# Own operation orders for the first two and last three iterations of a software-pipelined two-layer attention kernel, and reordered steady iterations

**Profile.** One profiled execution on the slowest core, in us unless ns is written; L12 is line 12 of the kernel. 1 busy time (PEld: TensorE's weight loads), 2 busy tenths in 40 slices (PEclk: granted clock), 3 DMA queues, 4 the chain that ended last, 5 costly groups with the idle time before them and its releaser, 6 DMA issues.

```text
span 1367.8 us, 20709 instructions
## 1 busy us (share of the span) xinstructions
PE 1265.5 (93%) x6896; PEld 592.0 (43%) x6896; DVE 1079.0 (79%) x932; ACT 770.8 (56%) x1377; POOL 787.5 (58%) x391
## 2 busy tenths in 40 slices
PE   2877899999999999999999999999999999999976
PEld 1523344444444444444444444444444444443432
DVE  5355798888888898888888798888889798888543
ACT  1243657565657666565656656565766656565522
POOL 0232747675674757675674757576574757556622
PEclk8588899999999999999999999999999999999988
DMA  7304251625435261625435261635435172534040
GB/s 247 100 11 126 57 142 38 172 77 130 118 89 145 59 165 40 170 79 128 120 86 146 48 172 47 162 87 122 127 77 147 40 181 52 137 88 109 16 109 15
DMA packets 77702, 142.99 MB, mean 105 GB/s; under 512 B 21280, under 2 KB 22816, under 8 KB 77600
## 3 DMA queue, kind: packets, MB, share of 16 engines
q1 hardware_dynamic: 68880, 126.17, 36.8%
q10 hardware_dynamic: 8720, 15.51, 3.6%
HBM read 32.02 MB, written 8.39 MB: 30 GB/s over the span
## 4 chain that ended last, share of the span: by engine, by line
PE 78%; DVE 11%; ACT 4%; issue 3%; DMA 2%; POOL 1%; ACTq 1%; POOLq 0%; DVEq 0%; SPq 0%
PE PX L440 22%; PE PO L383 9%; PE PS L360 9%; PE PX L467 7%; DVE NM L1043 6%; PE PS L372 5%; PE PO L403 4%; PE PX L307 4%; PE PM L331 4%; DVE NM L1036 3%; PE PM L392 2%; PE PM L458 2%; PE PO L406 2%; PE PX L418 2%; PE PM L340 2%
## 5 line engine op out<-in xcount | busy, mean ns | idle before, releaser
L710 ACT ACTIVATE E<-PS,KBIAS 128x512 f32<-128x512 f32 x512 | 339.1, 687 | 255.1 <-PE PS L360 234.4
L440 PE MATMUL PX<-WQKV,XNT 128*128 128x512 f32 x768 | 399.7, 611 | 15.6 <-ACT XNT L827 12.2
L1036 DVE TENSOR_REDUCE NM<-PM 128x4 f32<-128x2048 f32 x128 | 293.3, 2292 | 100.0 <-PE PM L331 97.0
L1282 POOL TENSOR_TENSOR E<-E 128x1024 f32<-128x1024 f32 x112 | 276.4, 2480 | 162.7 <-PE PO L383 141.0
L1312 POOL TENSOR_TENSOR KQLO<-E 128x1024 f32<-128x1024 f32 x64 | 151.6, 2368 | 253.8 <-ACT E L717 253.8
L360 PE MATMUL PS<-B,A 97*128 97x512 f32 x512 | 282.6, 594 | 9.7 <-ACT E L710 6.3
L1294 POOL TENSOR_TENSOR RQK<-RQK,HALF 128x16 f32<-128x16 f32 x64 | 201.3, 3145 | 38.1 <-DVE RQK L1123 34.8
L717 ACT ACTIVATE E<-PS 128x512 f32<-128x512 f32 x256 | 147.2, 597 | 118.0 <-PE PS L372 108.9
L1043 DVE TENSOR_REDUCE NM<-PM 128x8 f32<-128x2048 f32 x64 | 146.7, 2292 | 40.3 <-PE PM L340 40.0
L440 PEld LDWEIGHTS PX<-WQKV,XNT 128*128 128x128 f32 x768 | 132.8, 192 | 90.9 <-issue 64.3
L360 PEld LDWEIGHTS PS<-B,A 97*128 97x128 f32 x512 | 94.5, 194 | 139.3 <-issue 91.2
(11 more groups left out here) (80 smaller groups left out, 1407.4 us busy)
## 6 DMA issues: line engine op xcount, KB each, us to landing
A<-QHI SPq DMA_DIRECT2D x256, 64.0 KB, 2.0
B<-QHI SPq DMA_DIRECT2D x256, 64.0 KB, 2.0
A<-KQHI SPq DMA_DIRECT2D x128, 128.0 KB, 2.4
B<-KQHI SPq DMA_DIRECT2D x128, 128.0 KB, 2.4
XB<-x SPq DMA_DIRECT2D x16, 512.0 KB, 4.0
A<-QLO SPq DMA_DIRECT2D x128, 64.0 KB, 2.0
B<-QLO SPq DMA_DIRECT2D x128, 64.0 KB, 2.0
X<-x ACTq DMA_DIRECT2D x16, 512.0 KB, 4.8
```

Source lines behind the costliest of these rows:

```text
L440: last = mm(PX[:, :], XNT[:, c, t * P:(t + 1) * P], WQKV[:, c, part * DM:(part + 1) * DM], start=(c == 0), stop=(c == 3))
L710: fn(E[:, probs(seg, i, g), h, :], PS[n % 2][:, :], ACT.Exp, bias=KBIAS[:, g, b:b + 1], scale=SCALE).then_inc(exp_done, 1)
L1036: v.tensor_reduce(NM0[:, q, :].rearrange("p (h k) -> p h k", k=KB0)[:, :, kb], PM[:, :, :], axis=AX.X, op=ALU.max, negate=True).then_inc(m ...
L1282: g_.tensor_tensor(running(seg, i)[:, heads_, :], running(seg, i)[:, heads_, :], E[:, probs(seg, i, g), heads_, :], ALU.add).then_inc(done, 1)
```

**Old kernel.**

| | us |
|---|---|
| median of 3 runs (lowest to highest) | 1368.95 (1364.24 to 1370.3) |
| profiled execution, device time | 1369.83 |
| span of its profile | 1367.8 |
| busy in the span: PE / DVE / ACT / POOL | 1265.5 / 1079.0 / 770.8 / 787.5 |
| PE busy in 180 to 260, 260 to 340, 340 to 420 us | 78.56, 78.61, 78.61 of 80 each |
| PE busy in 80 to 120 us, four stretches of 10 | 6.34, 5.42, 4.93, 6.44 |
| PE busy in 1290 to 1320 us, three stretches of 10 | 7.62, 5.61, 8.15 |
| PE busy in 1340 to 1367.8 us, three stretches | 4.99, 6.74, 3.67 |

**Task.**

```python
def _L0_cond_ref(x, mask, Wq, Wo):            # x: B, D=256, T=512
    xt = jnp.transpose(x, (0, 2, 1))
    qh = (xt @ Wq.T).reshape(B, T, NH, dk).transpose(0, 2, 1, 3)
    scores = scale * jnp.einsum('bhqd,bhkd->bhqk', qh, qh)
    logits = (scores * cmask + (1.0 - cmask) * NEG) * rmask
    attn = jax.nn.softmax(logits, axis=-1)
    ctx = jnp.einsum('bhqk,bhkd->bhqd', attn, qh).transpose(0, 2, 1, 3).reshape(B, T, D)
    return jnp.transpose(ctx @ Wo.T, (0, 2, 1))

def _L1_cond_ref(x, emb, ...):                # x: B, n=256, dim=512; emb = the mask
    scale, shift = jnp.split(emb @ W_emb + b_emb, 2, axis=-1)
    xn = _rms_norm(x, g_norm) * (1.0 + scale) + shift
    q, k, v = ...                             # of xn @ W_qkv, 16 heads
    q, k = _rms_norm(q, g_q), _rms_norm(k, g_k)
    attn = jax.nn.softmax(jnp.einsum('bhqd,bhkd->bhqk', q, k) * d ** (-0.5), axis=-1)
    o = ...                                   # attn @ v, heads joined
    return o + o @ W_out

x = x + _L0_cond_ref(x, cond_2048, Wq, Wo)
x = x + _L1_cond_ref(x, cond_2048[:, None, :], ...)
```

**Patch.**

- `Order` takes orders for single iterations (`special`), and counts over them; `pipeline` calls a function of its own for iterations -1, 0, 15, 16 and 17 on every engine.
- The conditioning products are split into eight pieces and interleaved with the maxima of iteration -1; they use the bank PO. The wait for all weights and constants after iteration -1 is gone: each consumer waits, for element 0, for what it needs.
- The mask product of element 0 moves to VectorE, and its constants are set at other places in its order.
- The last element's two output halves use two banks, with their products interleaved and each waiting for its own part of the context; each half is stored as it is ready.
- In the steady iterations the order changes on all engines. Among others, `heads_rows` comes earlier on TensorE, the last operation on TensorE is now `values_and_sums1` behind `norm_rows`, and the `scale0`, `norm_heads` and key additions of GpSimd change places.

```diff
-    def __init__(self, *uses):
-        self.uses = uses
-        self.index = {key: n for n, (key, _, _) in enumerate(uses)}
+
+
+    def __init__(self, *uses, special=None):
+        self.uses, self.special = uses, special or {}
+
+    def of(self, i):
+        return self.special.get(i, self.uses)
...
     def upto(self, key, i, place=None):

-        n = 0
-        for j in range(-1, i + 1):
-            for k, (_, off, where) in enumerate(self.uses):
-                if (j < i or k <= self.index[key]) and 0 <= j + off < NB and place in (None, where):
-                    n += 1
-        return n
+        if i < -1:
+            return 0
+        return sum(self.count(j, None, place) for j in range(-1, i)) + self.count(i, self.find(key, i) + 1, place)

...
+CONTEXT_TAKEN = Order(
+    (("C", 3), -2, 0), ("A", 0, 0), ("B", 0, 0), (("C", 0), -1, 0), (("C", 1), -1, 0), (("C", 2), -1, 0),
+    special={
+        0: (
+            (("C", 3), -2, 0), (("C", 0), -1, 0), (("C", 1), -1, 0), (("C", 2), -1, 0), ("A", 0, 0), ("B", 0, 0)),
+        16: (
+            ("A", 0, 0), ("B", 0, 0), (("C", 3), -2, 0), (("C", 0), -1, 0), (("C", 1), -1, 0), (("C", 2), -1, 0)),
+        17: (
+            ("A", 0, 0), ("B", 0, 0), (("C", 0), -1, 0), (("C", 1), -1, 0), (("C", 2), -1, 0), (("C", 3), -2, 0)),
+    })
...
+        def output_bank(b, t):
+
+            return PM[:, 0, :] if b == NB - 1 and t == 1 else PX[:, :]
+
...
-        def pipeline(iteration, after_first):
-            iteration(-1)
-            after_first()
-            for i in range(NB + 2):
-                iteration(i)
+        def pipeline(steady, special):
+            for i in range(-1, NB + 2):
+                special.get(i, steady)(i)

         block = ctx.enter_context(nc.Block())

...
-            def modulation():
-                pe.wait_ge(mod_in.sem, 16 * 4)
-                for n in range(8):
-                    for c in range(4):
-                        last = mm(PS[0][:, n * NB:(n + 1) * NB], WEMB[:, c, n * P:(n + 1) * P], CT[:, c, :],
-                                  start=(c == 0), stop=(c == 3))
-                last.then_inc(mod_full.sem, 1)
-                pe.wait_ge(mod_done.sem, 1)
-                pe.wait_ge(weights_in.sem, 16 * 5)
-                pe.wait_ge(consts_set.sem, 4)
+            def modulation(n):
+                if n == 0:
+                    pe.wait_ge(mod_in.sem, 16 * 3)
+                    pe.wait_ge(ct_in.sem, 16)
+                for c in range(4):
+                    last = mm(PO[:, n * NB:(n + 1) * NB], WEMB[:, c, n * P:(n + 1) * P], CT[:, c, :],
+                              start=(c == 0), stop=(c == 3))
+                if n == 7:
+                    last.then_inc(mod_full.sem, 1)
...
             def values_weighted0(seg, i, q, g):
                 if g == 0:
                     pe.wait_ge(context_taken, CONTEXT_TAKEN.ahead(seg, i))
+                    if i == 0:
+                        pe.wait_ge(mod_done.sem, 1)
...
             def out0(i, b, mt):
                 pe.wait_ge(ctx_done.sem, ctx_done.at(b))
+                if b == 0:
+                    pe.wait_ge(weights_in.sem, 16 * 5)
...
             def out1(i, b, t, *cs):
+                bank = output_bank(b, t)
                 if cs[0] == 0:
-                    pe.wait_ge(ot_done.sem, ot_done.at(b))
-                    big(("w1", t), i)
+                    if b == 0:
+                        pe.wait_ge(wout_set.sem, 4)
+                    if b == NB - 1 and t == 1:
+                        pe.wait_ge(max_done, MAXES.total(QUAD))
+                        pe.wait_ge(bank_taken[0], MAXES.total(0))
+                    else:
+                        big(("w1", t), i)
                 for c in cs:
-                    last = mm(PX[:, :], OT[:, c, t * P:(t + 1) * P], WOUT[:, c, :], start=(c == 0), stop=(c == 3))
+                    pe.wait_ge(ot_done.sem, ot_done.at(b, c + 1))
+                    last = mm(bank, OT[:, c, t * P:(t + 1) * P], WOUT[:, c, :], start=(c == 0), stop=(c == 3))
                 if cs[-1] == 3:
                     last.then_inc(w1_full.sem, 1)
...
                     qk(i, 3, 3)
                 if l0:
                     values_weighted0("A", i, 0, 2)
+                if p0:
+                    project0(i, i + 1, 0)

                 step_b(0, 0)
                 step_b(0, 1)
-                if p0:
-                    project0(i, i + 1, 0)
+                if l1:
+                    heads_rows(i, i - 1, 0)
+                    heads_rows(i, i - 1, 1)
+                if p0:
+                    project0(i, i + 1, 1)
                 step_b(0, 2)
+                if l0:
+                    weights_summed0("A", i, 0)
                 step_b(0, 3)
-                if l0:
-                    weights_summed0("A", i, 0)
-                if l1:
-                    heads_rows(i, i - 1, 0)

                 step_b(1, 0)
-                if p0:
-                    project0(i, i + 1, 1)
+                if l1:
+                    heads_rows(i, i - 1, 2)
+                    heads_rows(i, i - 1, 3)
                 step_b(1, 1)
+                step_b(1, 2)
                 if l0:
                     values_weighted0("A", i, 0, 3)
-                if l1:
-                    heads_rows(i, i - 1, 1)
-                step_b(1, 2)
                 if p0:
                     project_mean(i, i + 1)
                 if l1:
-                    heads_rows(i, i - 1, 2)
+                    maxima1(i, i - 1, 0)
                 step_b(1, 3)
+                if l0:
+                    values_weighted0("B", i, 1, 0)
...

                 step_c(3, 0)
-                if l1:
-                    values_and_sums1(i, i - 1, 1)
-                if p0:
-                    maxima0(i, i + 1, 0, 3)
                 step_c(3, 1)
-                if l1:
-                    values_and_sums1(i, i - 1, 2)
+                if p0:
+                    rows0(i, i + 1, 0)
                 step_c(3, 2)
                 step_c(3, 3)
-                if p0:
-                    rows0(i, i + 1, 0)
                 if l0:
                     norm_rows(i, i)
+                if l1:
+                    values_and_sums1(i, i - 1, 2)
+
+            def iteration_before(i):
+                project0(i, i + 1, 0)
+                maxima0(i, i + 1, 0, 0)
+                project0(i, i + 1, 1)
+                maxima0(i, i + 1, 0, 1)
+                modulation(0)
+                modulation(1)
+                modulation(2)
+                maxima0(i, i + 1, 0, 2)
+                maxima0(i, i + 1, 0, 3)
+                modulation(3)
+                project_mean(i, i + 1)
+                rows0(i, i + 1, 0)
+                modulation(4)
+                modulation(5)
+                modulation(6)
+                modulation(7)
+
+            def iteration_0(i):
+                values0(i, i, 0)
+                score0("A", i, i, 0, 0, 0)
+                score0("A", i, i, 0, 0, 1)
+                maxima0(i, i, 1, 0)
+                score0("A", i, i, 0, 0, 2)
+                score0("A", i, i, 0, 0, 3)
+                score0("A", i, i, 0, 1, 0)
+                score0("A", i, i, 0, 1, 1)
+                maxima0(i, i, 1, 1)
+                score0("A", i, i, 0, 1, 2)
+                score0("A", i, i, 0, 1, 3)
+                project0(i, i + 1, 0)
+                score0("A", i, i, 0, 2, 0)
+                maxima0(i, i, 1, 2)
+                score0("A", i, i, 0, 2, 1)
...
+            def iteration_16(i):
+                qk(i, 0, 0, 1, 2, 3)
+                qk(i, 1, 0, 1, 2, 3)
+                qk(i, 2, 0, 1, 2, 3)
+                qk(i, 3, 0, 1, 2, 3)
+                values_and_sums1(i - 1, i - 2, 3)
+                out1(i, i - 2, 0, 0, 1, 2)
+                heads_rows(i, i - 1, 0)
+                heads_rows(i, i - 1, 1)
+                out1(i, i - 2, 0, 3)
+                heads_rows(i, i - 1, 2)
+                heads_rows(i, i - 1, 3)
+                out1(i, i - 2, 1, 0, 1)
+                maxima1(i, i - 1, 0)
+                out1(i, i - 2, 1, 2, 3)
+                maxima1(i, i - 1, 1)
+                maxima1(i, i - 1, 2)
+                values1(i, 0, 0, 1, 2)
+                maxima1(i, i - 1, 3)
+                values1(i, 0, 3)
+                rows1(i, i - 1)
+                values1(i, 1, 0, 1, 2)
+                score1(i, i - 1, 0, 0)
+                score1(i, i - 1, 0, 1)
+                values1(i, 1, 3)
+                score1(i, i - 1, 0, 2)
...
+                score1(i, i - 1, 3, 2)
+                score1(i, i - 1, 3, 3)
+                values_and_sums1(i, i - 1, 2)
+
+            def iteration_17(i):
+                out1(i, i - 2, 1, 0)
+                out1(i, i - 2, 0, 0)
+                values_and_sums1(i - 1, i - 2, 3)
+                out1(i, i - 2, 0, 1)
+                out1(i, i - 2, 1, 1)
+                out1(i, i - 2, 0, 2)
+                out1(i, i - 2, 1, 2)
+                out1(i, i - 2, 0, 3)
```

(224 more changed lines are left out.)

742 lines of the change are left out of this document (558 added, 184 removed), and 35 rows, old and new, of tables (BIG, special).

**Effect.** The kernel now needs 3.0% less time.

The median of four runs went from 1367.67 us (1364.24 to 1370.30) to 1326.01 us (1322.52 to 1329.30): the ratio is 0.970, with a 95% interval of 0.966 to 0.973. The profiled executions have spans of 1367.8 and 1322.8 us, 45.0 us apart. The page after: the table of the engines, and the rows of the 40 slices for PE and its granted clock.

A forecast was written before the change was run, and what follows sets the result against it. The prediction took TensorE to bound the middle and chains of waits the two ends. Its terms, 12 + 8 + 18 + 5 = 43 us off, gave 1326 us, range 1300 to 1350.

The forecast's parts named there:

- Head: Before iteration 0's first transpose: about half the conditioning products move into gaps between maxima, first scores stop awaiting all weights; about 12 us.
- The second reason given: At the start of the kernel: the first scores no longer wait for all weights; no size of its own, within 12 us.
- Iteration 0: TensorE is busy only 23 of 40 us from 80 to 120 us; an order without missing phases' holes saves 8 us.
- Tail: Last iterations: output products fill the wait for norms, last output halves start early, value products fill maxima gaps; 18 us.
- three steps: At the end: element 14's output products fill the norms wait; three quarters of last output halves run early; value products fill gaps.
- The third step: At the end of the kernel: value products go in the gaps of the maxima; no size of its own, within 18 us.
- Middle: Steady iterations: moving a product behind the transposes covers the 12.2 us wait for modulated rows; net 5 us after earlier head transposes.
- The other side: Steady order: GpSimd, VectorE and ScalarE can't follow; TensorE stalls 3.5 us more in 14 iterations, 49 us, 1375 us; slower 0.07.

**Why the prediction was right, and where its steps missed.**

The prediction was 1326 us from four terms: 12 us in the head, 8 in iteration 0, 18 in the tail and 5 in the middle. The measured time is 1326.0 us. The main cause is the two ends: with the new orders of iterations -1, 0, 15, 16 and 17 alone the kernel took 1331.55 us, 36.0 us less than the kernel before on the same chip, and with the new steady order alone 1364.82 us, 2.7 us less. The new orders of iterations -1 and 0 alone gave 19.0 us, those of iterations 15 to 17 alone 15.8 us. Most of TensorE's idle time lay there: 72 of 102 us before, though the ends are only 15% of the span.

That the sum meets the time to the microsecond is luck. Its terms missed by 1.0 to 2.4 us in both directions, part of what they found came from causes that the prediction did not have, and iteration 1 gave 1.6 us that no term names. Single runs of the changed kernel lie between 1322.5 and 1329.3 us. The medians are 41.7 us apart; the profiled executions, from which the terms below are read, are 45.0 us apart. The terms, by the two traces:

**Head, 12 us predicted, 13.4 us found: the size held, more than half of the cause did not.** The conditioning products, 13.48 us in one block on the chain before, leave 6.64 us behind the last maximum after, as the prediction had it. With them put back into one block, and nothing else changed, the first transposes came 5.2 us later, at 41.29 instead of 36.10 us, and the kernel took 3.6 us longer. So the placing explains 5.2 of the 13.4 us. The second reason given, that the first scores no longer wait for all weights, was worth nothing as far as weights go: in the kernel before, VectorE's additions to `WOUT`, which wait for all weights, began while the products were just starting (timeline before; start us, duration us, engine, line, operation):

```profile
34.52 13.67 PE L281 MATMUL PS<-CT,E 128*128 128x16 f32 x64
...
34.91 0.89 DVE L1012 TENSOR_TENSOR WOUT<-WOUT,IDENT 128x128 f32<-128x128 f32 x4
...
49.51 1.11 PE L323 MATMUL PM<-IDENT,QF 128*128 128x128 f32 x4 [1.32 <-DVE SMOD L1017]
```

So the weights were there 13 us before the block ended. What TensorE did wait for at the same place, 1.3 us, was VectorE's result of the conditioning (the last row above); the new order asks for that result only at the weighted values of element 0. The largest part the prediction did not count: the mask product on VectorE instead of GpSimd, with one of VectorE's two long constant rows moved behind it, let the first projection start at 8.01 us instead of 13.67 us.

```profile
8.01 3.75 PE L398 MATMUL PX<-XB,WQ 128*128 128x512 f32 x4 [8.01 <-DVE XB L1554]
```

The transpose of the maxima followed at 29.1 us instead of 34.3 us, 5.2 us earlier, and 7.0 us earlier, at 27.4 us, when no conditioning products stood between the maxima. These 7.0 us, the 1.3 us and the 5.2 us of the placing make up the head's gain, within 0.1 us. No run moved the mask product or the constant row back by itself; their share is read from the traces.

**Iteration 0, 8 us predicted, 7.0 us found, only partly where the prediction looked.** An order without the holes of missing phases was to save them; the prediction pointed at the thin stretch from 80 to 120 us. Its second half gave nothing: the chain of reciprocals, context and output products from the weight sums of segment B to the row transposes took 20.5 us before and 21.2 us after, and TensorE is as thin there as ever (busy 11.9 and 12.5 us). The gain lies ahead of these sums, from the first transposes to these weight sums: 48.3 us before (49.51 to 97.84) and 40.6 us after (36.10 to 76.72), with TensorE busy 36.2 and 35.1 us. The largest wait that went is inside the named stretch, right before the sums: the old order puts maxima of the next element ahead of them, and TensorE waited 4.6 us until VectorE had read these. The new order has the next maxima behind the sums; a wait of 4.5 us for VectorE stands there, beside the chain that makes the context.

```profile
97.84 1.94 PE L392 MATMUL PM<-E,ONES 128*32 128x512 f32 x8 [4.58 <-DVE NM L1036]
...
85.62 0.80 PE L422 MATMUL PM<-QHI 32*128 32x512 f32 x4 [4.53 <-DVE NM L1565]
```

The first row is the kernel before (L392 are the weight sums), the second the kernel after (L422 are the maxima). No run moved these maxima by themselves.

**Tail, 18 us predicted, 15.6 us found (16.2 with iteration 15).** Two of its three steps held, and the sum was 2 us too large. TensorE's wait for GpSimd's norms of the heads fell from 5.4 to 0.6 us. The last part, from the end of the last weighted values to the end of the span, fell from 18.4 to 8.5 us: six of the eight output products, in two banks, have begun when the last part of the context is ready at 1317.20 us, and the granted clock of that stretch is 1.00 instead of 0.75. With those halves in one bank behind the whole context again, the kernel took 1337.29 us, 11.3 us more by the medians and 8.0 us more by the profiled executions; that makes it at least half of the tail's gain. The third step, value products in the gaps of the maxima, shows no gain: TensorE's waits for these maxima went from 2.5 to 4.3 us. A wait that the prediction did not name went instead, 3.6 us for GpSimd's sums over the keys.

**Middle, 5 us predicted, 6.7 us found in iterations 2 to 14, mostly for a reason that the prediction did not have.** By the medians the new steady order was worth 5.5 us on top of the new ends and 2.7 us alone. The prediction expected the wait for the modulated rows, 12.2 us in 14 iterations, to be covered. It was covered, and brought nearly nothing: a typical iteration went from 77.1 to 76.97 us, since three new waits for ScalarE and VectorE, 14.3 us together, came with the new order; all of TensorE's waits from iteration 2 to 15 went from 22.5 to 17.0 us, and its matmuls were recorded a little longer (75.7 us busy in 77.1 us before, 76.0 in 77.0 us after). Over 13 iterations that is 1.7 us. Most of the rest is in two long iterations of the kernel before, 79.0 and 79.7 us, which make 4.5 us. In the old order, the negated maxima of the next element are transposed as one of the last steps of an iteration, and a transfer carries them to the score operand; the first score of the next iteration waits for it. Around one long iteration of the kernel before (79.0 us), the timeline:

```profile
737.84 0.53 ACTq L754 DMA_DIRECT2D B<-NMT  x1
...
740.02 1.10 PE L440 MATMUL PX<-WQKV,XNT 128*128 128x512 f32 x2 [0.94 <-ACT XNT L827]
742.72 0.71 PE L360 MATMUL PS<-B,A 97*128 97x512 f32 x2 [1.60 <-issue]
```

and the transfers of this tile, the one in that stretch and all 37 from 200 to 1160 us:

```profile
DMA to landing us min/median/max: 4.8/4.8/4.8
...
DMA to landing us min/median/max: 1.8/2.2/4.8
```

737.84 and 4.8 us make 742.64, and the score starts at 742.72. A typical score of the old order starts 3.0 us after the issue of the transfer (660.66 to 663.69). In the kernel after the transpose comes earlier and more products stand between; the score starts 5.4 us after the issue:

```profile
637.27 0.53 ACTq L1092 DMA_DIRECT2D B<-NMT  x1
...
642.66 1.02 PE L453 MATMUL PS<-B,A 97*128 97x512 f32 x2
```

Late transfers still occur there (up to 3.7 us), and none of iterations 2 to 14 takes more than 77.04 us. Over all profiles iterations 2 to 14 took 1005.5, 1007.0, 1007.5 and 1009.9 us with the old steady order, and 1000.5, 1000.7, 1000.8 and 1001.5 us with the new one. That the room for this transfer is the reason is read from the coinciding times; no run changed it by itself.

**The other side did not come.** The price feared was that GpSimd could not follow the earlier head transposes; TensorE's wait there went from 1.3 to 0.3 us. The danger in the steady order showed elsewhere: alone, without the orders for the ends, it brings the row transposes of iteration 0 3.5 us later and makes iteration 15 1.6 us longer.

**What to carry to other kernels.**

Where the limiting engine is busy 98% of the middle, the idle time of the pipeline's ends is most of the gain that is left, and here it added up (19.0 and 15.8 us alone, 36.0 us together): order each partial iteration for the phases it has, and split the last products so that they start with the parts at hand. A wait that is taken off a full engine brings only what no other wait takes up: read the distance of two iterations, not the sum of the waits. Look at the iterations one by one as well: a transfer whose median (2.2 us here) fits its room (3.0 us) may still cost time in the iterations where it is late.

**What the runs showed of the hardware.**

A stretch at the lower granted clock followed two short gaps of TensorE. In another long iteration of the kernel before (79.7 us), the row transfer landed 4.0 us after its issue, TensorE idled twice for 0.85 us within three microseconds, and then the granted clock stood at 0.50 (1.2 GHz) in one of the stretches that follow: in the timeline, two products of 512 columns took 1.91 us at 1130.71 us and 1.10 us at 1127.87 us. The windows view (us, busy us of PE, PEld, DVE, ACT and POOL with counts, then granted clock, DMA share and GB/s):

```profile
1125.00:1128.00 3.00, 1.99 (x16) 1.54 (x15) 2.39 (x6) 2.21 (x6) 0.00 (x0) 1.00 0.88 268
1128.00:1130.00 2.00, 1.15 (x3) 0.34 (x4) 1.97 (x2) 0.26 (x1) 1.60 (x1) 0.98 0.58 156
1130.00:1132.00 2.00, 2.00 (x5) 1.21 (x4) 2.00 (x2) 1.41 (x3) 0.75 (x1) 0.50 0.42 103
1132.00:1134.00 2.00, 2.00 (x5) 0.86 (x3) 0.16 (x1) 1.03 (x2) 1.70 (x2) 0.67 0.40 98
1134.00:1136.00 2.00, 2.00 (x10) 0.68 (x8) 1.09 (x1) 0.81 (x2) 0.81 (x1) 1.00 0.43 104
```

In the iteration at 737 us, gaps of 0.94 and 1.60 us left the clock at 1.00, so a gap does not always have this price; that the gaps were the cause at 1130 us is read from the order of events alone.

The conditioning products stream 16 columns each, yet 64 of them take 13.7 us, 215 ns each, at a granted clock of 0.50: TensorE's weight loads, which put the fixed operand of a product into the array, fill the same time (PEld, timeline before).

```profile
34.35 13.74 PEld L281 LDWEIGHTS PS<-CT,E 128*128 128x128 f32 x64
```

The Trainium skill, page "TensorE: Matmul & The Clock Gate", section "LDWEIGHTS (loading the stationary operand)", puts the time of a weight load down to its columns, here 128, at 107 ns by its formula. The trace agrees that the load and not the streamed columns sets the time: eight products with loads of the same size that stream only 1 column each took 231 ns each at the same clock (1.85 us from 27.38 us on, kernel after). Its 215 ns are twice the figure, and the measurement decides.
